# Linear attention in chunks: the product across two chunks by a chunk state instead of by masked scores

## The chip, the cores and the metric

One core of a Trainium2 chip runs the whole program. The metric is the device time of one execution in microseconds, median of several runs. The engines are TensorE (matmuls into PSUM), VectorE, ScalarE and GpSimd; SyncE starts the transfers. They run side by side and meet only through semaphores.

## What is computed

The reference is one transformer block with modulation: `x + ga * attn(LN(x) * (1 + ca) + sa)`, and behind it a gated feed-forward part with its own norm. Batch 4, 256 tokens each, width 512; 32 query heads in 8 groups of 4, each group with one key and value head, head size 128, chunks of 128 tokens. The attention is linear with decays. Per head, with `G` the cumulative sum of the decay exponents in a chunk:

```python
scores = jnp.einsum('bhnid,bhnjd->bhnij', qc, kc)
decay = jnp.where(causal, jnp.exp(G[..., :, None] - G[..., None, :]), 0.0)
y_intra = jnp.einsum('bhnij,bhnjd->bhnid', scores * decay, xc)      # xc = v * dt
k_dec = kc * jnp.exp(Glast - G)[..., None]
cstates = jnp.einsum('bhnjd,bhnje->bhnde', k_dec, xc)
y_inter = jnp.einsum('bhnid,bhnde->bhnie', qc * jnp.exp(G)[..., None], prev)
y = (y_intra + y_inter) / rms * gnorm_w * silu(gate)                # then @ Wo.T
```

A batch has two chunks, so `prev` is zero for chunk 0, and for chunk 1 it is the state of chunk 0. All of it is in float32; large products are split into a high and a low part (three matmuls each).

## The kernel before

A prologue (norm, modulation, decay rates, first projections) ends about 79 us into the span. Then comes the group loop `groups`: for each of 8 groups g, eight steps t = 0 to 7, one for each chunk of each batch (batch b = t // 2, chunk c = t % 2); seven groups run in a hardware loop, and of the last one steps 0 to 3 are the same without the loads for a next group, and steps 4 to 7 are `tail`. A feed-forward block follows. Even steps are chunk 0 of a batch, odd steps chunk 1.

Each engine has its own function `step`, which gives the order of its queue; engines execute strictly in that order, and a wait holds all that is behind it.

TensorE: scores (L664, ps_s), in even steps the cross scores (L684, ps_x: queries of chunk 1 against keys of chunk 0), q_block (12 matmuls, q projection for a later step), out_product (12, ps_o, needs z_hi and z_lo of the step before), in odd steps two transposes of the key (L561), y_product (ps_y: in odd steps first L673, v of chunk 0 times cross in fp32, then three products with the split probabilities), g_block without its last quarter (9), the sum of squares (L691 with sq_hi, L693 with sq_lo, into ps_ss), the rest of g_block (3), and in even steps kv_batch (24 matmuls with 256 columns).

VectorE: probabilities (L1176, four instructions), in odd steps rotate_k, gate, prob_lo, q_cos (L979), in even steps cross_probabilities (L1187: `cross = ps_x * weight * expg`, four instructions), then for t = 1 to 4 of groups with a successor the casts wq_hi and wg_hi of the next weights (L44; at t = 5 wkv_hi), then rotate_q_add into qT (L987, needs q_sin of GpSimd), add_out (L1005, x1 + ps_o), sq_lo (L49), z, the low parts of the weights, normed_z (needs rms), cap, z_lo (L49).

ScalarE: prob_hi, the half swap of q (L757, L758), squares (L856, L857), in odd steps the copy of kT, decays (L787), rms (L862, L865), the gate's exponentials, z_hi, and in even steps copy_v and exp_g (L777).

GpSimd: q_sin (L1327, after the swap), in odd steps v_lo (L49) for the next batch, in even steps the mask on the next decays (L1320, after exp_g).

SyncE loads decays and weights ahead; the change does not touch its queue.

Of the kernel before, what the change touches and what calls it, by code (L numbers as in the profile page):

```python
# [10 lines left out]
P = 128  # L11
B, L, HID = 4, 256, 512
H, KVH, D = 32, 8, 128
CHUNK = 128
# [180 lines left out]
def block_attention(nc, cst, x1, hT_hi, hT_lo, tok, modT, gnorm, ident, modrow, gT_dram,  # L195
                    x_in, cT_in, wmod_in, wq_in, wg_in, wkv_in, wo_in, win_in, rows_in,
                    gnorm_in, cst_in, wgu_in, norm_rows, raw_pair):
    with ExitStack() as ctx:
# [6 lines left out]
        def sem(name):  # L205
# [15 lines left out]
        kT = sb("kT", [P, 2, CPB * CHUNK])  # L221
        expg = sb("expg", [P, GRP, CHUNK])
        scal = sb("scal", [P, NT, 3, GRP])

        kr = sb("kr", [P, CPB, D])
        v = sb("v", [P, 2, CPB, D])
        cross = sb("cross", [P, GRP, CHUNK])

# [15 lines left out]
        future = sb("future", [P, CHUNK])  # L244
        ps_q, ps_g, ps_kv, ps_s, ps_y, ps_x, ps_ss, ps_o = (
            ps(n) for n in ("ps_q", "ps_gt", "ps_kv", "ps_s", "ps_y", "ps_x", "ps_ss", "ps_o"))

# [4 lines left out]
        win, win_hi, win_lo = (w[:].rearrange("p (k h) -> p k h", k=KT) for w in (q_cos, sq_hi, sq_lo))  # L252
        rows = cross[:, 1, 0:2 * H].rearrange("p (r h) -> p r h", r=2)
        rate = cross[:, 1, 2 * H:3 * H]
        cT, sig_c = (cross[:, 2, i * KT * B:(i + 1) * KT * B] for i in range(2))
# [4 lines left out]
        tri = cross[:, 0]  # L260
        hf = dec[:, 1].rearrange("p (s h) c i -> p s (h c) i", s=2)
# [5 lines left out]
                          for i in range(2))  # L267
        ps_zT = ps_gT = [ps_x, ps_ss]

# [12 lines left out]
        norm = Norm(ctx, nc, "1", norm_rows, x1, hT_hi, hT_lo, modT[:, 0], modT[:, 1], ident,  # L282
                    [ps_s, ps_y, ps_x, ps_ss], True, hf)
        norm2 = Norm(ctx, nc, "2", norm_rows, x1, None, None, None, None, None, None, True, None)
# [23 lines left out]
        y_ready = sem("y_ready")  # L308
        x_ready = sem("x_ready")
        ss_ready = sem("ss_ready")  # L310
# [17 lines left out]
        dec_done = sem("dec_done")  # L328
        cross_done = sem("cross_done")
        prob_done = sem("prob_done")  # L330
# [184 lines left out]
        def _(pe):  # L515
# [164 lines left out]

            def cross_scores(g, t):

                b, half = t // 2, t // 4
# [12 lines left out]
            def step(g, t, project, next_batch, next_group):  # L696
                b, c = t // 2, t % 2
                scores(g, t)
                if c == 0:
                    cross_scores(g, t)  # L700
                if project:
                    q_block(g, t)
                out_product(g, t)
                if c == 1 and next_batch:
                    k_turn(g, b)
                y_product(g, t)
                if project:
                    g_block(g, t, 0, KT - 1)
                square_sum(g, t)
                if project:  # L710
                    g_block(g, t, KT - 1, KT)
                if c == 0 and next_batch:
                    kv_batch(g, b)

            def tail(g, t):
# [8 lines left out]
                if c == 0:  # L724
                    cross_scores(g, t)
                    scores(g, t + 1)
# [24 lines left out]
        def _(act):  # L751
# [39 lines left out]
            def copy_v(g, b):  # L791
                act.wait_ge(kv_ready, g * 4 + (b + 2))
                ps_v = ps_kv[:].rearrange("p (c d) -> p c d", c=CPB)[:, :, D:2 * D]
                nc.scalar.activation(v[:, (b + 1) % 2], ps_v, ACT.Copy)
                nc.scalar.activation(v_hi[:, (b + 1) % 2], ps_v, ACT.Copy).then_inc(v_done, 1)
# [56 lines left out]
            def squares(g, t, tail=False):  # L852
# [22 lines left out]
            def step(g, t, project, next_batch, next_group):  # L875
# [3 lines left out]
                squares(g, t)  # L879
                if c == 1:  # L880
                    copy_kT(g, b)
# [9 lines left out]
            def tail(g, t):  # L891
# [4 lines left out]
                if t == 5:  # L896
                    copy_kT(g, b)
                    decays(g, t + 1)
                if t == 4:
                    copy_v(g, b)  # L900
# [15 lines left out]
        def _(dve):  # L916
# [263 lines left out]

            def cross_probabilities(g, t):

                b = t // 2
                dve.wait_ge(x_ready, g * 4 + (b + 1))
                dve.wait_ge(expg_done, g * 4 + (b + 1))
# [35 lines left out]
            def step(g, t, project, next_batch, next_group):  # L1221
# [34 lines left out]
            def tail(g, t):  # L1256
# [7 lines left out]
                gated_y(g, t)  # L1264
                if c == 0:
                    cross_probabilities(g, t)
                if t == 4:
# [47 lines left out]
        def _(pool):  # L1315
# [40 lines left out]
            split_v_lo(0, -1)  # L1356

            def step(g, t, project, next_batch, next_group):
# [368 lines left out]
```

## Time and profile before

| | |
|---|---|
| median of 3 runs | 1125.54 us (1122.88 to 1125.71) |
| profiled execution | 1122.88 us, span 1121.1 us |
| mean granted TensorE clock | 0.983 |
| TensorE busy | 1072.6 us, 96% |
| VectorE, ScalarE, GpSimd busy | 74%, 53%, 22% |

Times in the trace are microseconds from the start of the span. One pass of a matmul is one row; an fp32 matmul has two. Matmuls are pipelined, so their rows overlap, and what one costs is the distance from start to start, not its length. An instruction of another engine that is held after its start shows a longer duration, with no idle time before it. A row's bracket names the idle time before it and what ended it.

### The profile page before, as it was taken

The numbers are of one execution on the slowest core, as the hardware profiler recorded it, in microseconds if no ns is written. First come the engines' busy times: TensorE is split into PE (matmuls) and PEld (weight loads), VectorE is DVE, ScalarE is ACT, GpSimd is POOL, SyncE is SP. The second block draws the span as 40 slices with busy tenths as digits, with TensorE's granted clock in tenths as the row PEclk, the third lists the DMA queues.
The fourth block names the chain that finished last, engine by engine and source line by source line (L and its number), as shares of the span: only waits on it lengthen the run. The fifth ranks groups of instructions, "written<-read, shape, count | busy, mean of one in ns | idle before, by whom it ended". The sixth has DMA issues, their size and how long they took to land. (4 is left out here: it accounts for less than half of the span.)

```text
span 1121.1 us, 14535 instructions
## 1 busy us (share of the span) xinstructions
PE 1072.6 (96%) x4744; PEld 819.8 (73%) x4744; DVE 833.7 (74%) x1560; ACT 597.0 (53%) x1225; POOL 245.0 (22%) x163
## 2 busy tenths in 40 slices
PE   5889999999999999999999999999998959999898
PEld 1657777777777777777777777777775348888676
DVE  5778887888888788878888887888777685343411
ACT  3446666666666666666665666656664334222300
POOL 3412222222222222222222222222222520000000
PEclk9989999999999999999999999999999879999999
DMA  6122301211131023012201310230022231111011
GB/s 221 57 69 65 116 20 37 86 63 19 37 112 37 19 66 121 19 37 78 72 19 37 112 37 19 63 118 24 20 95 106 101 132 39 56 37 57 29 38 37
DMA packets 37464, 70.89 MB, mean 63 GB/s; under 512 B 2936, under 2 KB 19576, under 8 KB 35520
## 3 DMA queue, kind: packets, MB, share of 16 engines
q1 hardware_dynamic: 36720, 70.16, 19.6%
q10 hardware_dynamic: 720, 0.43, 0.1%
q8 instruction: 13, 0.21, 0.1%
q14 instruction: 11, 0.09, 0.0%
HBM read 68.33 MB, written 2.24 MB: 63 GB/s over the span
## 5 line engine op out<-in xcount | busy, mean ns | idle before, releaser
L1327 POOL TENSOR_TENSOR q_sin<-q_sin,cst 128x512 f32<-128x512 f32 x64 | 92.4, 1444 | 349.7 <-ACT q_sin L758 349.6
L1320 POOL TENSOR_TENSOR dec<-dec,future 128x1024 f32<-128x1024 f32 x31 | 78.1, 2521 | 274.0 <-ACT expg L777 274.0
L54 PE MATMUL ps_q<-hT_hi,wq_hi 128*128 128x512 f32 x256 | 126.4, 494 | 3.0 <-DVE q_cos L979 2.2
L856 ACT ACTIVATE work<-ps_y 128x512 f32<-128x512 f32 x64 | 38.3, 599 | 170.1 <-PE ps_y L56 168.0
L54 PE MATMUL ps_o<-wo_hi,z_hi 128*128 128x512 f32 x260 | 103.8, 399 | 3.1 <-DVE z_lo L49 3.1
L54 PE MATMUL ps_gt<-hT_hi,wg_hi 128*128 128x512 f32 x256 | 102.0, 398 | 2.0 <-DVE sg L999 2.0
L56 PE MATMUL ps_o<-wo_hi,z_lo 128*128 128x512 f32 x260 | 103.3, 397 | 0.0
L55 PE MATMUL ps_o<-wo_lo,z_hi 128*128 128x512 f32 x260 | 102.9, 396 | 0.0
L56 PE MATMUL ps_q<-hT_hi,wq_lo 128*128 128x512 f32 x256 | 102.0, 399 | 0.0
L55 PE MATMUL ps_gt<-hT_lo,wg_hi 128*128 128x512 f32 x256 | 101.8, 398 | 0.0
L55 PE MATMUL ps_q<-hT_lo,wq_hi 128*128 128x512 f32 x256 | 101.7, 397 | 0.0
L56 PE MATMUL ps_gt<-hT_hi,wg_lo 128*128 128x512 f32 x256 | 101.7, 397 | 0.0
L1214 DVE TENSOR_TENSOR work<-work,rms 128x512 f32<-128x512 f32 x64 | 44.3, 692 | 52.5 <-ACT rms L865 52.5
L1176 DVE SCALAR_TENSOR_TENSOR work<-ps_s,scal,dec 128x128 f32<-128x128 f32 x240 | 67.5, 344 | 20.7 <-DVE z_lo L49 11.1
L787 ACT ACTIVATE dec<-dec,scal 128x128 f32<-128x128 f32 x256 | 81.8, 402 | 1.8 <-DVE scal L957 1.8
L54 PE MATMUL ps_kv<-wkv_hi,hT_hi 128*128 128x256 f32 x256 | 73.0, 285 | 0.0
L56 PE MATMUL ps_kv<-wkv_hi,hT_lo 128*128 128x256 f32 x256 | 72.4, 283 | 0.0
L55 PE MATMUL ps_kv<-wkv_lo,hT_hi 128*128 128x256 f32 x256 | 72.2, 282 | 0.0
L54 PEld LDWEIGHTS ps_q<-hT_hi,wq_hi 128*128 128x128 f32 x256 | 48.4, 189 | 27.5 <-issue 17.7
L664 PE MATMUL ps_s<-qT,kT 128*128 128x512 f32 x128 | 65.5, 593 | 3.0 <-DVE qT L987 3.0
L55 PEld LDWEIGHTS ps_q<-hT_lo,wq_hi 128*128 128x128 f32 x256 | 48.8, 191 | 23.6 <-issue 14.4
L869 ACT ACTIVATE prob_hi<-work 128x512 fp32r<-128x512 f32 x60 | 38.0, 633 | 50.6 <-DVE work L1176 50.6
(247 smaller groups left out, 2719.0 us busy)
## 6 DMA issues: line engine op xcount, KB each, us to landing
dec<-gT_dram SPq DMA_DIRECT2D x32, 512.0 KB, 5.4
raw_q<-wq_in SPq DMA_DIRECT2D x32, 256.0 KB, 2.7
raw_g<-wg_in SPq DMA_DIRECT2D x32, 256.0 KB, 2.9
raw_o<-wo_in SPq DMA_DIRECT2D x8, 1024.0 KB, 7.3
raw_pair<-wkv_in SPq DMA_DIRECT2D x8, 512.0 KB, 4.5
raw_pair<-wgu_in SPq DMA_DIRECT2D x6, 512.0 KB, 3.2
raw_gu<-wgu_in SPq DMA_DIRECT2D x5, 512.0 KB, 3.3
qT<-wmod_in SPq DMA_DIRECT2D x2, 1024.0 KB, 6.9
```

The costliest lines, as they stand in the source:

```text
L54: pe.matmul(out, w_hi, x_hi, start=first, stop=False)
L55: pe.matmul(out, w_hi, x_lo, start=False, stop=False)
L56: return pe.matmul(out, w_lo, x_hi, start=False, stop=last)
L664: nc.tensor.matmul(ps_s[:].rearrange("p (h i) -> p h i", h=GRP), kT[:, b % 2, c * P:(c + 1) * P], qT[:, half, :, rows_of(t)], start=True, ...
L787: last = nc.scalar.activation(cell, cell, ACT.Exp, bias=scal[:, bn * CPB + c, 0, h:h + 1])
L856: nc.scalar.activation(sq, ps_y[:], ACT.Square).then_inc(sq_done, 1)
L869: nc.scalar.activation(prob_hi[:], prob[:], ACT.Copy).then_inc(phi_done, 1)
L1176: last = nc.vector.scalar_tensor_tensor(dest[:, h], ps_s[:, h * P:(h + 1) * P], scal[:, t, 1, h:h + 1], dec[:, b % 2, h, c], ALU.mult, ALU ...
L1214: nc.vector.tensor_tensor(z[:], z[:], rms[:].rearrange("p (h i) -> p h i", h=GRP), ALU.mult).then_inc(z_done, 1)
L1320: nc.gpsimd.tensor_tensor(cells, cells, future[:].unsqueeze(1).broadcast_to([P, GRP * CPB, CHUNK]), ALU.add).then_inc(mask_done, 1)
L1327: nc.gpsimd.tensor_tensor(q2, q2, sinT, ALU.mult).then_inc(qsin_done, 1)
```

## The change

The contribution of chunk 0 to the outputs of chunk 1 was computed as scores between the chunks, weighted, times v. It is now computed through the state of chunk 0: vw = v * weight for each of the 4 heads (GpSimd), state = keys transposed times vw (TensorE, one matmul with 512 columns), copied from PSUM (ScalarE), and then state times q * exp(G), one matmul with 128 columns for each head. The weighting of the query is a product on GpSimd. v has one buffer instead of two, and copy_v waits for vw_done; expg is replaced by qe with two buffers, and exp_g no longer waits for the cross products. Some small tensors of the prologue lie in vw and state instead of cross; ps_st takes the place of ps_x.

```diff
@@ TensorE
                 if c == 1:
-                    pe.wait_ge(cross_done, g * 4 + (b + 1))
-                    nc.tensor.matmul(ps_y[:], v[:, b % 2, 0], cross[:].rearrange("p h i -> p (h i)"),
-                                     start=True, stop=False)
+                    pe.wait_ge(qe_done, g * 4 + (b + 1))
+                    pe.wait_ge(state_done, g * 4 + (b + 1))
+                    for h in range(GRP):
+                        nc.tensor.matmul(ps_y[:, h * P:(h + 1) * P], state[:, h], qe[:, b % 2, h],
+                                         start=h == 0, stop=False)
...
-            def cross_scores(g, t):
-                nc.tensor.matmul(ps_x[:].rearrange("p (h i) -> p h i", h=GRP),
-                                 kT[:, b % 2, 0:P], qT[:, half, :, rows_of(t + 1)],
-                                 start=True, stop=True).then_inc(x_ready, 1)
+            def chunk_state(g, b):
+                pe.wait_ge(vw_done, g * 4 + (b + 1))
+                nc.tensor.matmul(ps_st[:].rearrange("p (h e) -> p h e", h=GRP), kr[:, 0],
+                                 vw[:], start=True, stop=True).then_inc(st_ready, 1)
...
                 scores(g, t)
-                if c == 0:
-                    cross_scores(g, t)
                 if project:
                     q_block(g, t)
                 out_product(g, t)
                 if c == 1 and next_batch:
                     k_turn(g, b)
                 y_product(g, t)
+                if c == 0:
+                    chunk_state(g, b)
@@ ScalarE
-                if b >= 0:
-                    act.wait_ge(cross_done, g * 4 + (b + 1))
-                nc.scalar.activation(expg[:], dec[:, par, :, 1], ACT.Exp).then_inc(expg_done, 1)
+                nc.scalar.activation(qe[:, par], dec[:, par, :, 1], ACT.Exp).then_inc(expg_done, 1)
...
+            def copy_state(g, b):
+                act.wait_ge(st_ready, g * 4 + (b + 1))
+                nc.scalar.activation(state[:].rearrange("p h e -> p (h e)"), ps_st[:], ACT.Copy)\
+                    .then_inc(state_done, 1)
...
                 squares(g, t)
-                if c == 1:
+                if c == 0:
+                    copy_state(g, b)
+                else:
                     copy_kT(g, b)
                 decays(g, t + 1)
@@ VectorE
-            def cross_probabilities(g, t):
-                for h in range(GRP):
-                    last = nc.vector.scalar_tensor_tensor(
-                        cross[:, h], ps_x[:, h * P:(h + 1) * P], scal[:, t, 2, h:h + 1],
-                        expg[:, h], ALU.mult, ALU.mult)
-                last.then_inc(cross_done, 1)
...
                 rotate_q_cos(g, t)
-                if c == 0:
-                    cross_probabilities(g, t)
@@ GpSimd
-            def split_v_lo(g, b):
+            def weigh_v(g, b):
                 bn = (b + 1) % B
                 pool.wait_ge(v_done, g * 4 + (b + 2))
-                split_lo(nc.gpsimd, v_lo[:, bn % 2], v[:, bn % 2], v_hi[:, bn % 2])\
-                    .then_inc(vlo_done, 1)
+                split_lo(nc.gpsimd, v_lo[:, bn % 2], v[:], v_hi[:, bn % 2]).then_inc(vlo_done, 1)
+                pool.wait_ge(scal_done, g * 4 + (b + 2))
+                nc.gpsimd.tensor_tensor(
+                    vw[:], v[:, 0].unsqueeze(1).broadcast_to([P, GRP, D]),
+                    scal[:, bn * CPB, 2].unsqueeze(2).broadcast_to([P, GRP, D]), ALU.mult)\
+                    .then_inc(vw_done, 1)
+
+            def weigh_q(g, b):
+                bn = (b + 1) % B
+                pool.wait_ge(rope_done, g * 8 + (4 * ((b + 1) // 2) + 4))
+                at = (bn % 2 * CPB + 1) * P
+                nc.gpsimd.tensor_tensor(qe[:, bn % 2], qe[:, bn % 2], qT[:, bn // 2, :, at:at + P],
+                                        ALU.mult).then_inc(qe_done, 1)
...
                 if project:
                     rotate_q_sin(g, t)
                 if c == 1 and next_batch:
-                    split_v_lo(g, b)
-                if c == 0 and next_batch:
-                    mask(g, b)
+                    weigh_v(g, b)
+                if c == 0:
+                    weigh_q(g, b - 1)
+                    if next_batch:
+                        mask(g, b)
```

In `tail`, chunk_state takes the place of cross_scores behind y_product, copy_state comes behind squares, and the cross products leave VectorE's queue.

## Rows read from the trace of the kernel before

**Rows 1.** The page of the profile, busy time of each engine over the span.
```profile
PE 1072.6 (96%) x4744; PEld 819.8 (73%) x4744; DVE 833.7 (74%) x1560; ACT 597.0 (53%) x1225; POOL 245.0 (22%) x163
```

**Rows 2.** Groups by line: count, busy us, mean ns, idle before.
```profile
L1187 DVE SCALAR_TENSOR_TENSOR cross<-ps_x,scal,expg 128x128 f32<-128x128 f32 x128 | 35.7, 341 | 0.0
...
L856 ACT ACTIVATE work<-ps_y 128x512 f32<-128x512 f32 x64 | 38.3, 599 | 170.1 <-PE ps_y L56 168.0 <-DVE z_lo L49 2.1
```

**Rows 3.** Timeline of TensorE, steps t = 0, 1, 3 and 4: start us, us, engine, line.
```profile
491.01 1.02 PE L664 MATMUL ps_s<-qT,kT 128*128 128x512 f32 x2
...
491.87 1.02 PE L684 MATMUL ps_x<-qT,kT 128*128 128x512 f32 x2
...
501.34 0.40 PE L693 MATMUL ps_ss<-sq_lo,ones_r 128*128 128x512 f32 x1
...
502.27 0.28 PE L54 MATMUL ps_kv<-wkv_hi,hT_hi 128*128 128x256 f32 x1
...
505.02 0.28 PE L56 MATMUL ps_kv<-wkv_hi,hT_lo 128*128 128x256 f32 x1
...
505.14 1.02 PE L664 MATMUL ps_s<-qT,kT 128*128 128x512 f32 x2
...
515.69 0.39 PE L693 MATMUL ps_ss<-sq_lo,ones_r 128*128 128x512 f32 x1
...
531.03 1.02 PE L664 MATMUL ps_s<-qT,kT 128*128 128x512 f32 x2
...
542.51 1.02 PE L664 MATMUL ps_s<-qT,kT 128*128 128x512 f32 x2
...
553.02 0.51 PE L693 MATMUL ps_ss<-sq_lo,ones_r 128*128 128x512 f32 x1
...
556.93 1.02 PE L664 MATMUL ps_s<-qT,kT 128*128 128x512 f32 x2
```

**Rows 4.** Timeline of VectorE, steps t = 7, 0, 1, 3 and 4.
```profile
486.49 1.13 DVE L987 TENSOR_TENSOR qT<-q_cos,q_sin 128x512 f32<-128x512 f32 x1 [0.65 <-POOL q_sin L1327]
...
500.32 0.69 DVE L49 TENSOR_TENSOR sq_lo<-work,sq_hi 128x512 fp32r<-128x512 f32 x1 [0.28 <-ACT sq_hi L857]
...
514.74 0.68 DVE L49 TENSOR_TENSOR sq_lo<-work,sq_hi 128x512 fp32r<-128x512 f32 x1
...
537.28 0.92 DVE L44 CAST wq_hi<-raw_q 128x512 fp32r<-128x512 f32 x1
...
538.12 0.95 DVE L44 CAST wg_hi<-raw_g 128x512 fp32r<-128x512 f32 x1
...
540.57 0.69 DVE L49 TENSOR_TENSOR sq_lo<-work,sq_hi 128x512 fp32r<-128x512 f32 x1 [0.31 <-ACT sq_hi L857]
...
549.38 1.11 DVE L1187 SCALAR_TENSOR_TENSOR cross<-ps_x,scal,expg 128x128 f32<-128x128 f32 x4
...
550.42 0.41 DVE L44 CAST wq_hi<-raw_q 128x512 fp32r<-128x512 f32 x1
...
552.28 0.68 DVE L49 TENSOR_TENSOR sq_lo<-work,sq_hi 128x512 fp32r<-128x512 f32 x1
```

**Rows 5.** Timeline of GpSimd in the same steps.
```profile
486.35 0.72 POOL L49 TENSOR_TENSOR v_lo<-v,v_hi 128x256 fp32r<-128x256 f32 x1
...
497.17 1.28 POOL L1327 TENSOR_TENSOR q_sin<-q_sin,cst 128x512 f32<-128x512 f32 x1 [10.10 <-ACT q_sin L758]
...
511.76 1.18 POOL L49 TENSOR_TENSOR v_lo<-v,v_hi 128x256 fp32r<-128x256 f32 x1
...
537.87 0.92 POOL L49 TENSOR_TENSOR v_lo<-v,v_hi 128x256 fp32r<-128x256 f32 x1
...
548.82 1.29 POOL L1327 TENSOR_TENSOR q_sin<-q_sin,cst 128x512 f32<-128x512 f32 x1 [10.04 <-ACT q_sin L758]
```

**Rows 6.** Table of waits: us in total, times, longest us.
```profile
ACT rms L862 <- PE ps_ss L693: 19.5, 33, 2.5
...
PE ps_y L54 <- DVE prob_lo L49: 3.6, 2, 2.4
```

More of the change, by code:

```diff
@@ L221, in block_attention @@
         kT = sb("kT", [P, 2, CPB * CHUNK])
-        expg = sb("expg", [P, GRP, CHUNK])
+        qe = sb("qe", [P, 2, GRP, CHUNK])
         scal = sb("scal", [P, NT, 3, GRP])
         kr = sb("kr", [P, CPB, D])
-        v = sb("v", [P, 2, CPB, D])
-        cross = sb("cross", [P, GRP, CHUNK])
+        v = sb("v", [P, CPB, D])
+        vw = sb("vw", [P, GRP, D])
+        state = sb("state", [P, GRP, D])
         work = sb("work", [P, GRP, CHUNK])
@@ L244, in block_attention @@
         future = sb("future", [P, CHUNK])
-        ps_q, ps_g, ps_kv, ps_s, ps_y, ps_x, ps_ss, ps_o = (
-            ps(n) for n in ("ps_q", "ps_gt", "ps_kv", "ps_s", "ps_y", "ps_x", "ps_ss", "ps_o"))
+        ps_q, ps_g, ps_kv, ps_s, ps_y, ps_st, ps_ss, ps_o = (
+            ps(n) for n in ("ps_q", "ps_gt", "ps_kv", "ps_s", "ps_y", "ps_st", "ps_ss", "ps_o"))
         silu_c = sb("silu_c", [P, KT * B])
         win, win_hi, win_lo = (w[:].rearrange("p (k h) -> p k h", k=KT) for w in (q_cos, sq_hi, sq_lo))
-        rows = cross[:, 1, 0:2 * H].rearrange("p (r h) -> p r h", r=2)
-        rate = cross[:, 1, 2 * H:3 * H]
-        cT, sig_c = (cross[:, 2, i * KT * B:(i + 1) * KT * B] for i in range(2))
+        rows = vw[:, 1, 0:2 * H].rearrange("p (r h) -> p r h", r=2)
+        rate = vw[:, 1, 2 * H:3 * H]
+        cT, sig_c = (vw[:, 2, i * KT * B:(i + 1) * KT * B] for i in range(2))
         z1, za, zs, zs2, zq, gdec = (
@@ L259, in block_attention @@
         zT = gT = [sq[0:H], rms[0:H]]
-        tri = cross[:, 0]
+        tri = state[:, 0]
         hf = dec[:, 1].rearrange("p (s h) c i -> p s (h c) i", s=2)
@@ L267, in block_attention @@
                           for i in range(2))
-        ps_zT = ps_gT = [ps_x, ps_ss]
+        ps_zT = ps_gT = [ps_st, ps_ss]
         wmod[GA] = raw_o
@@ L282, in block_attention @@
         norm = Norm(ctx, nc, "1", norm_rows, x1, hT_hi, hT_lo, modT[:, 0], modT[:, 1], ident,
-                    [ps_s, ps_y, ps_x, ps_ss], True, hf)
+                    [ps_s, ps_y, ps_st, ps_ss], True, hf)
         norm2 = Norm(ctx, nc, "2", norm_rows, x1, None, None, None, None, None, None, True, None)
@@ L308, in block_attention @@
         y_ready = sem("y_ready")
-        x_ready = sem("x_ready")
+        st_ready = sem("st_ready")
         ss_ready = sem("ss_ready")
@@ L328, in block_attention @@
         dec_done = sem("dec_done")
-        cross_done = sem("cross_done")
+        vw_done = sem("vw_done")
+        qe_done = sem("qe_done")
+        state_done = sem("state_done")
         prob_done = sem("prob_done")
@@ L679, in y_product @@
                                c == 0, True).then_inc(y_ready, 1)
-            def cross_scores(g, t):
-                b, half = t // 2, t // 4
-                nc.tensor.matmul(ps_x[:].rearrange("p (h i) -> p h i", h=GRP),
-                                 kT[:, b % 2, 0:P], qT[:, half, :, rows_of(t + 1)],
-                                 start=True, stop=True).then_inc(x_ready, 1)
+            def chunk_state(g, b):
+                pe.wait_ge(vw_done, g * 4 + (b + 1))
+                nc.tensor.matmul(ps_st[:].rearrange("p (h e) -> p h e", h=GRP), kr[:, 0],
+                                 vw[:], start=True, stop=True).then_inc(st_ready, 1)
             def square_sum(g, t):
@@ L724, in tail @@
                 if c == 0:
-                    cross_scores(g, t)
+                    chunk_state(g, b)
                     scores(g, t + 1)
@@ L792, in copy_v @@
                 act.wait_ge(kv_ready, g * 4 + (b + 2))
+                if b >= 0:
+                    act.wait_ge(vw_done, g * 4 + (b + 1))
                 ps_v = ps_kv[:].rearrange("p (c d) -> p c d", c=CPB)[:, :, D:2 * D]
-                nc.scalar.activation(v[:, (b + 1) % 2], ps_v, ACT.Copy)
+                nc.scalar.activation(v[:], ps_v, ACT.Copy)
                 nc.scalar.activation(v_hi[:, (b + 1) % 2], ps_v, ACT.Copy).then_inc(v_done, 1)
@@ L898, in tail @@
                     decays(g, t + 1)
+                if c == 0:
+                    copy_state(g, b)
                 if t == 4:
@@ L1179, in probabilities @@
                 last.then_inc(prob_done, 1)
-            def cross_probabilities(g, t):
-                b = t // 2
-                dve.wait_ge(x_ready, g * 4 + (b + 1))
-                dve.wait_ge(expg_done, g * 4 + (b + 1))
-                for h in range(GRP):
-                    last = nc.vector.scalar_tensor_tensor(
-                        cross[:, h], ps_x[:, h * P:(h + 1) * P], scal[:, t, 2, h:h + 1],
-                        expg[:, h], ALU.mult, ALU.mult)
-                last.then_inc(cross_done, 1)
             def split_prob_lo(g, t, tail=False):
@@ L1264, in tail @@
                 gated_y(g, t)
-                if c == 0:
-                    cross_probabilities(g, t)
                 if t == 4:
@@ L1355, in _ @@
                     nc.gpsimd.memset(x1[:], 0.0).then_inc(zeros_done, 1)
-            split_v_lo(0, -1)
+            weigh_v(0, -1)
             def step(g, t, project, next_batch, next_group):
@@ L1363, in step @@
                 if c == 1 and next_batch:
-                    split_v_lo(g, b)
-                if c == 0 and next_batch:
-                    mask(g, b)
+                    weigh_v(g, b)
+                if c == 0:
+                    weigh_q(g, b - 1)
+                    if next_batch:
+                        mask(g, b)
             def tail(g, t):
```

## The prediction

> **What bounds the kernel now.** I read the page first, for who is busy: TensorE is at 96% of the span, VectorE at 74%, ScalarE at 53%, GpSimd at 22% [rows 1]. So nothing is won by relieving VectorE as such; what counts is TensorE's own work and the few places where it waits. The timeline of TensorE shows those. In the group loop a step starts with the scores matmul (L664). Step t = 0 lasts 505.14 - 491.01 = 14.13 us, while step t = 4, with the same matmuls, lasts 556.93 - 542.51 = 14.42 us [rows 3]. The table of waits does not show this: the matmul ends are modelled and overlap. The place is the second half of the sum of squares (L693), which needs sq_lo from VectorE. In t = 0 it starts 10.33 us into the step, in t = 4 10.51 us, 0.06 us after sq_lo ended (552.28 + 0.68 = 552.96), and another 0.10 us is lost behind it [rows 3, 4]. The reader is to see this: sq_lo is the hand-over at which VectorE can stop TensorE, and the distance is small. In t = 0 it ended at 501.01, 0.33 us before its use; in t = 1 at 515.42 against 515.69 [rows 3, 4]. From that comes the rule of this sum: an end of sq_lo at E costs TensorE E + 0.06 + 0.10 - N, where N is the start that TensorE's own work allows.
>
> Behind it hang the rms, z, z_lo and the probabilities of the next step, so a late sq_lo moves VectorE's next step by as much as TensorE's, and stalls of successive steps add.
>
> **What GpSimd does to VectorE.** The timelines of both side by side show it. At t = 7 VectorE's add into qT starts at 486.49 while GpSimd runs v_lo until 487.07; it takes 1.13 us instead of 0.68 and ends 0.55 us after v_lo [rows 4, 5]. At t = 3 the cast wq_hi takes 0.92 us, the next, wg_hi, 0.95; the same cast takes 0.41 at t = 4 [rows 4]. Between them GpSimd's v_lo (537.87, 0.92 us, against 0.72 at 486.35) had its turn [rows 5]. So operations of VectorE that read two SBUF tensors, and its casts, exclude GpSimd's tensor operations, and of two that want to run, the waiting one goes next. By the Trainium skill, SBUF — State Buffer, section "Who interferes with whom", the two engines exclude each other in this way, and an instruction of VectorE with at most one SBUF input stays out of this. By that rule add_out (which reads ps_o) is never held and sq_lo is; the sum would not change by it, but the rival without blocking would be excluded.
>
> **The change part by part.**
>
> TensorE, removed and added 512-column products: cross_scores goes, chunk_state comes, both fp32 with 512 columns and one weight tile: 491.87 - 491.01 = 0.86 us each way [rows 3], net nothing. It moves from ahead of q_block to behind y_product, still ahead of L693, so N stays 10.33 us in even steps.
>
> TensorE, the product into ps_y: one fp32 matmul with 512 columns (0.86) becomes four with 128 columns and their own weights, each two passes, so eight passes. Their price is not in the trace. From below: the same column work, 0.86, so nothing. From the nearest row with a weight load per short matmul: the 24 of kv_batch start (505.02 - 502.27) / 23 = 0.120 us apart [rows 3], 8 x 0.12 = 0.96. From above: every weight load exposed, mean 819.8 / 4744 = 0.173 us [rows 1], 8 x 0.173 = 1.38 more. I take 0.96, since the kv passes are loaded and streamed in the same rhythm: +0.10 per batch, 32 batches, +3.1 us. TensorE: Matmul & The Clock Gate of the Trainium skill (Part 3, "The mechanism" and "What overlaps and what doesn't") lets a weight load overlap running matmuls only in other row groups. By that rule all eight loads would be exposed, and the change would cost 44 us more; the kv rows disagree, since a 0.173 us load and a matmul fit in 0.120 us.
>
> ScalarE: copy_state adds a 128x512 evacuation, 0.60 us as in L856 [rows 2], 19 us in all. It stands between squares and decays of even steps, whose next consumer, the rms, often waits for ps_ss (33 times, 19.5 us) [rows 6]; and since y_product comes 0.86 us earlier without cross_scores, its squares do too. Cost nothing; without that cover it would be up to 0.6 us for each of 32 batches, 19 us.
>
> VectorE: four cross products of 0.34 us go from even steps [rows 2], 1.04 us of its time (549.38 to 550.42) [rows 4], 33 us in all. In t = 0 and 6 VectorE then only waits for q_sin.
>
> GpSimd: each batch gains weigh_q and the product vw, both 128x512. Nearest row: q_sin, 128x512, 1.28 us [rows 5], so 82 us in all. From above, v_lo's 0.72 us for half the columns, twice, 1.44. GpSimd has the time; the question is what it excludes. weigh_q stands right behind q_sin in even steps, where GpSimd's next instruction starts before VectorE has taken the signal (v_lo 486.35, qT 486.49) [rows 4, 5]. The mask behind it waits for the end of the step anyway.
>
> - t = 0: q_sin ends at 498.45, weigh_q at 499.70. The add into qT ends 0.55 later, add_out (0.60 from start to start, as the steps between 550.42 and 552.28 give) follows, sq_lo ends at 501.46 instead of 501.01. Cost 501.46 + 0.16 - 501.34 = 0.28 us. t = 6 has the same order: 0.28.
> - t = 4: without cross the cast waits for the end of q_sin (548.82 + 1.29 = 550.11) instead of starting at 550.42; then cast, weigh_q, cast, add, add_out. sq_lo moves by -0.31 + 1.24 = +0.93, and it has no slack: 0.93 us. t = 2 is alike: 0.93.
> - t = 1: v_lo (511.76, 1.18) ends at 512.94, the cast wq_hi, then due, goes, then vw for 1.24, then wg_hi. sq_lo ends at 516.66; cost 516.66 + 0.16 - 515.69, less 0.11 because TensorE itself comes later, 1.02 us.
> - t = 3: wg_hi ends at 539.07, vw at 540.29, the add 0.55 later at 540.84, add_out, sq_lo at 542.05; it was 541.26. With N 10.55 us into the step as in t = 1 (531.03 + 10.55) [rows 3], cost 0.52 us.
> - t = 5 and 7: the add is waiting when v_lo ends and goes first, vw falls under add_out and is over when sq_lo comes: nothing.
>
> Sum per group 0.28 + 1.02 + 0.93 + 0.52 + 0.93 + 0 + 0.28 + 0 = 3.96 us; seven groups 27.7. The four normal steps of the last group load no heads: 0.6. In the tail VectorE is ahead of TensorE (two waits for prob_lo, 3.6 us) [rows 6], and two sets of cross products go from there: -2.0. All: 27.7 + 0.6 + 3.1 - 2.0 = +29.4 us. The profiled execution took 1122.9 us (span 1121.1 and 1.8 around it); it becomes 1152. The median of the runs, 1125.5, lies 2.7 above the profiled one, so a median of up to 1155 would be no contradiction.
>
> **Rivals.**
>
> - Only weigh_q hurts: vw finds a gap or VectorE's casts go first in t = 1 and 3. For it: order between the two is read from few rows. 1152.3 - 7 x 1.54 = 1141.5.
> - No added blocking, the side of faster. VectorE's even step is 1.04 us shorter, the 0.28 us stalls of t = 2 and 4 vanish (-3.9 in seven groups), +3.1 for the passes, -2.0 in the tail: 1122.9 - 2.8 = 1120.1. It decides if weigh_q holds VectorE for less than about 0.3 us, as when the add into qT took its turn before it. Against it: 486.35 and 486.49, and in t = 2 and 4 weigh_q is in the path in either order.
> - The eight passes expose their weight loads: 1.38 x 32 = 44 us more, 1196; half of them 1174.
> - GpSimd's products with a repeated or strided input cost 1.44 us and not 1.28: 0.16 more in six steps of each group, 1159.
>
> **How the numbers follow.** My forecast with its last variant (1146 to 1162) gets 0.60, weigh_q alone 0.18, no added blocking 0.12, exposed weight loads 0.06, the rest, something still slower in ScalarE's order, 0.04. A measurement of this kernel tells about 0.3% (3.4 us) from no change; 1120 lies 2.8 to 5.4 us below the two bases, so its 0.12 is split: faster 0.08, within 0.3% 0.07 with what of the second rival shrinks, slower 0.85. The range goes from 1130 (stalls a quarter of the sum) to 1168 and leaves out the third case and most of the fourth.
>
> **What would show it.** Step lengths between scores: about 14.4 (t = 0, 6), 12.6 (t = 1), 15.1 to 15.3 (t = 2, 4), 12.1 (t = 3), 11.6 (t = 5, 7). The add into qT takes about 1.8 us in t = 0 and 6; one of the casts 1.6 us in t = 1, 2 and 4; L693 starts right behind sq_lo in six steps of eight. The four products into ps_y take 0.96 us together. ScalarE's rms still waits for ps_ss. I am wrong if the qT add of t = 0 starts before weigh_q, if the eight passes are further apart than 0.13 us, or if steps grow with sq_lo on time.

## The result and the profile after

The changed kernel takes 1146.16 us (median of 4, 1145.55 to 1146.24), the kernel before beside it 1125.62 us (4 runs, 1122.88 to 1126.54). The ratio is 1.0182, 95% interval 1.017 to 1.0195: 20.5 us slower. The forecast was 1152 us with a range of 1130 to 1168.

The profiled execution has a span of 1146.1 us, 25.0 more than before. Busy time from the page, to be held against [rows 1]:

```profile
PE 1084.5 (95%) x4936; PEld 836.9 (73%) x4936; DVE 855.0 (75%) x1432; ACT 612.4 (53%) x1257; POOL 328.4 (29%) x227
```

TensorE is busy for 11.9 us more and GpSimd for 83.4 us more. VectorE lost four products a batch and yet is busy for 21.3 us more: the first sign that its instructions are held.

The timeline of TensorE, from step t = 7 of one group into t = 0, 1, 2, 3 of the next and to the start of t = 4 (L667 is scores, L697 the second half of the sum of squares, L678 the product of the state and qe), against [rows 3]:

```profile
501.25 1.06 PE L678 MATMUL ps_y<-qe,state 128*128 128x128 f32 x8
...
506.09 1.02 PE L667 MATMUL ps_s<-qT,kT 128*128 128x512 f32 x2
...
516.59 0.50 PE L697 MATMUL ps_ss<-sq_lo,ones_r 128*128 128x512 f32 x1
...
520.48 1.02 PE L667 MATMUL ps_s<-qT,kT 128*128 128x512 f32 x2
...
531.68 0.50 PE L697 MATMUL ps_ss<-sq_lo,ones_r 128*128 128x512 f32 x1 [0.44 <-DVE sq_lo L49]
...
532.71 1.02 PE L667 MATMUL ps_s<-qT,kT 128*128 128x512 f32 x2
...
543.88 0.50 PE L697 MATMUL ps_ss<-sq_lo,ones_r 128*128 128x512 f32 x1 [0.70 <-DVE sq_lo L49]
...
547.79 1.02 PE L667 MATMUL ps_s<-qT,kT 128*128 128x512 f32 x2
...
559.57 1.02 PE L667 MATMUL ps_s<-qT,kT 128*128 128x512 f32 x2
```

| step t | 0 | 1 | 2 | 3 | 4 | 5 | 6 | 7 |
|---|---|---|---|---|---|---|---|---|
| before, us | 14.13 | 11.48 | 14.41 | 11.48 | 14.42 | 11.48 | 14.13 | 11.48 |
| after, us | 14.39 | 12.24 | 15.06 | 11.75 | 15.07 | 11.51 | 14.40 | 11.50 |
| forecast, us | 14.4 | 12.6 | 15.1 to 15.3 | 12.1 | 15.1 to 15.3 | 11.6 | 14.4 | 11.6 |

Each length is the distance of two starts of the scores matmul. The sum of the differences is 2.91 us a group, 20.4 us in seven groups. The reader is to see the brackets behind L697: the waits now show even in a view that hides most of them. The table of waits (engine, waiting tile and line, releaser: total us, count, longest) has them too, against [rows 6]:

```profile
PEld ps_ss L697 <- DVE sq_lo L49: 32.4, 47, 1.1
```

VectorE in the same steps (L1000 is the add into qT), against [rows 4]:

```profile
513.64 1.69 DVE L1000 TENSOR_TENSOR qT<-q_cos,q_sin 128x512 f32<-128x512 f32 x1 [0.74 <-POOL q_sin L1325]
...
528.57 1.26 DVE L44 CAST wg_hi<-raw_g 128x512 fp32r<-128x512 f32 x1
...
539.59 1.01 DVE L44 CAST wq_hi<-raw_q 128x512 fp32r<-128x512 f32 x1
...
540.52 1.51 DVE L44 CAST wg_hi<-raw_g 128x512 fp32r<-128x512 f32 x1
...
543.15 0.68 DVE L49 TENSOR_TENSOR sq_lo<-work,sq_hi 128x512 fp32r<-128x512 f32 x1
...
555.75 1.52 DVE L1000 TENSOR_TENSOR qT<-q_cos,q_sin 128x512 f32<-128x512 f32 x1
```

and GpSimd (L1325 q_sin, L1343 weigh_q, L1333 vw), against [rows 5]:

```profile
513.50 1.29 POOL L1343 TENSOR_TENSOR qe<-qe,qT 128x512 f32<-128x512 f32 x1
...
528.26 1.28 POOL L1333 TENSOR_TENSOR vw<-v,scal 128x512 f32<-128x512 f32 x1
...
539.02 1.29 POOL L1325 TENSOR_TENSOR q_sin<-q_sin,cst 128x512 f32<-128x512 f32 x1 [9.48 <-ACT q_sin L762]
...
540.27 1.47 POOL L1343 TENSOR_TENSOR qe<-qe,qT 128x512 f32<-128x512 f32 x1
...
555.50 1.22 POOL L1333 TENSOR_TENSOR vw<-v,scal 128x512 f32<-128x512 f32 x1
```

At t = 0 the add into qT (513.64) and weigh_q (513.50) overlap, and the add takes 1.69 us instead of 0.68. At t = 1 the cast wg_hi of 528.57 waits for vw (528.26) and takes 1.26 us. At t = 2 the cast wg_hi of 540.52 is held from one side by weigh_q until 541.74 and takes 1.51 us instead of 0.41. At t = 3 the add (555.75) waits for vw. In each case sq_lo follows late, and L697 starts right behind it (543.88, sq_lo ending at 543.83); the same distance of 0.06 us stands at t = 0 to 4 and at t = 6, six steps of eight, as the prediction said.

Where the 25.0 us of the two spans went: the start of the group loop is 2.16 us later (81.00 against 78.84); the first seven groups take 21.71 more (742.92 against 721.21), of it 20.4 by the table and 1.3 because the very first step takes 15.78 us instead of 14.22; the last group's steps 0 to 3 take 1.08 more; the rest, tail and feed-forward block, 0.05. The first two of these go with TensorE's granted clock in the one profiled execution. The first step of the loop in each kernel, before and after (the stretch, its length, the busy time of TensorE, its weight loads, VectorE, ScalarE and GpSimd, the granted clock, then the transfers):

```profile
78.84:93.06 14.22, 14.22 (x69) 11.44 (x70) 9.82 (x21) 8.89 (x19) 1.30 (x1) 1.00 0.47 147
...
81.00:96.78 15.78, 15.78 (x69) 12.44 (x70) 10.63 (x17) 9.49 (x20) 3.37 (x3) 0.89 0.44 133
```

The clock is 1.00 in the first and 0.89 in the second, and between 60 us and the loop it is 0.91 and 0.84. The kernels before_memset and product_early below have the prologue of before unchanged, and first steps of 15.81 and 15.91 us at 0.89; v_vector has the prologue of the changed kernel, and 14.21 us at 1.00. So these 3.5 us are not shown to be the change's; without them the spans differ by 21.5 us, near the 20.5 of the medians.

### The profile page after: what moved, and what is told of

The parts are those of the page before. It is cut to its first block and busy times, and to the rows that moved or that the text cites. A ratio compares the mean times of both kernels' runs of the same rounds, so it can differ in the third digit from the quotient of the medians.

```text
span 1146.1 us, 14892 instructions
## 1 busy us (share of the span) xinstructions
PE 1084.5 (95%) x4936; PEld 836.9 (73%) x4936; DVE 855.0 (75%) x1432; ACT 612.4 (53%) x1257; POOL 328.4 (29%) x227
## 5 line engine op out<-in xcount | busy, mean ns | idle before, releaser
L1325 POOL TENSOR_TENSOR q_sin<-q_sin,cst 128x512 f32<-128x512 f32 x64 | 92.1, 1439 | 319.4 <-ACT q_sin L762 319.3
L54 PE MATMUL ps_q<-hT_hi,wq_hi 128*128 128x512 f32 x256 | 126.6, 495 | 1.6 <-DVE q_cos L992 1.6
L54 PE MATMUL ps_gt<-hT_hi,wg_hi 128*128 128x512 f32 x256 | 114.6, 448 | 3.6 <-DVE sg L1012 3.6
L54 PE MATMUL ps_o<-wo_hi,z_hi 128*128 128x512 f32 x260 | 104.2, 401 | 3.1 <-DVE z_lo L49 3.1
L55 PE MATMUL ps_o<-wo_lo,z_hi 128*128 128x512 f32 x260 | 103.1, 397 | 0.0
L55 PE MATMUL ps_gt<-hT_lo,wg_hi 128*128 128x512 f32 x256 | 101.9, 398 | 0.0
L55 PE MATMUL ps_q<-hT_lo,wq_hi 128*128 128x512 f32 x256 | 101.5, 397 | 0.0
L1000 DVE TENSOR_TENSOR qT<-q_cos,q_sin 128x512 f32<-128x512 f32 x64 | 73.8, 1153 | 17.6 <-POOL q_sin L1325 17.6
L54 PE MATMUL ps_kv<-wkv_hi,hT_hi 128*128 128x256 f32 x256 | 73.2, 286 | 0.0
L55 PE MATMUL ps_kv<-wkv_lo,hT_hi 128*128 128x256 f32 x256 | 72.6, 284 | 0.0
L871 ACT ACTIVATE rms<-ps_ss,eps_col 128x512 f32<-128x512 f32 x64 | 44.1, 689 | 50.8 <-PE ps_ss L697 50.1
L667 PE MATMUL ps_s<-qT,kT 128*128 128x512 f32 x128 | 65.8, 595 | 4.0 <-DVE qT L1000 4.0
L54 PEld LDWEIGHTS ps_q<-hT_hi,wq_hi 128*128 128x128 f32 x256 | 48.5, 189 | 25.5 <-issue 16.6
```

Source lines behind the costliest of these rows:

```text
L54: pe.matmul(out, w_hi, x_hi, start=first, stop=False)
L55: pe.matmul(out, w_hi, x_lo, start=False, stop=False)
L667: nc.tensor.matmul(ps_s[:].rearrange("p (h i) -> p h i", h=GRP), kT[:, b % 2, c * P:(c + 1) * P], qT[:, half, :, rows_of(t)], start=True, ...
L871: nc.scalar.activation(rms[:], ps_ss[:], ACT.Ln, bias=eps_col[:], scale=1.0 / D)\
L1000: nc.vector.tensor_tensor(qT[:, half, j], q_cos[:], q_sin[:], ALU.add)\
L1325: nc.gpsimd.tensor_tensor(q2, q2, sinT, ALU.mult).then_inc(qsin_done, 1)
```

## The experiments

Theory 1: operations of GpSimd and VectorE exclude each other, GpSimd's two new products hold VectorE's casts and adds, sq_lo comes late, TensorE waits. Rivals: TensorE's own narrow products, ScalarE's copy of the state, GpSimd's or VectorE's load as such. All ratios are to the kernel before, run in turn on the same chip (medians 1125.2 to 1126.0).

**q_early.** weigh_q stands ahead of q_sin.

```diff
-                if project:
-                    rotate_q_sin(g, t)
...
                 if c == 0:
+                    if project:
+                        pool.wait_ge(zlo_done, g * 8 + (t + 1))
                     weigh_q(g, b - 1)
+                if project:
+                    rotate_q_sin(g, t)
```

> In the even steps GpSimd's weigh_q stands ahead of q_sin instead of behind it, and waits until z_lo of the step before is done, so that it runs while VectorE reads ps_s for the probabilities. Theory 1, exclusion (VectorE's adds and casts are held by GpSimd's product, sq_lo comes late, TensorE waits at the second half of the sum of squares): all even steps fall to TensorE's own 14.13 us, from 14.39, 15.06, 15.07 and 14.40, that is 2.4 us in each of seven groups, 17 us, about 1129 us; odd steps stay at 12.24, 11.51, 11.75 and 11.50. Theory 2, the cost is TensorE's own new products or ScalarE's copy of the state: nothing changes, 1146 us.

Measured 1129.95 us, ratio 1.0035 [1.0022, 1.0047]: 16.2 us of the 20.5 are gone by moving one instruction. Steps t = 2 and 3 in its timeline, with weigh_q now at the start of t = 2:

```profile
426.80 1.29 POOL L1343 TENSOR_TENSOR qe<-qe,qT 128x512 f32<-128x512 f32 x1 [6.44 <-DVE z_lo L49]
...
423.53 1.02 PE L667 MATMUL ps_s<-qT,kT 128*128 128x512 f32 x2
...
437.65 1.02 PE L667 MATMUL ps_s<-qT,kT 128*128 128x512 f32 x2
...
449.42 1.02 PE L667 MATMUL ps_s<-qT,kT 128*128 128x512 f32 x2
```

14.12 and 11.77 us: the even step is TensorE's own, the odd one has kept its wait.

**v_vector.** vw is formed by VectorE between prob_lo and q_cos of the even step; copy_v waits for vlo_done as well.

```diff
@@ GpSimd, weigh_v
-                pool.wait_ge(scal_done, g * 4 + (b + 2))
-                nc.gpsimd.tensor_tensor(vw[:], ...
@@ VectorE, step
                 split_prob_lo(g, t)
+                if c == 0:
+                    weigh_v(g, b)
                 rotate_q_cos(g, t)
@@ VectorE, tail
                     guard_gate(0)
+                if c == 0:
+                    weigh_v(g, b)
                 gated_y(g, t)
```

> The product vw goes from GpSimd to VectorE, in the even step between prob_lo and q_cos, where VectorE is idle for 0.53 us; weigh_q stays behind q_sin. Theory 1, exclusion: steps t = 1 and 3 fall from 12.24 and 11.75 to 11.5 us, even steps rise by at most 0.1 us each, in all 4 to 7 us less, 1139 to 1142 us. Theory 2, TensorE's products or ScalarE's copy: odd steps stay, and VectorE's 0.6 us more comes on top, 1146 us or more. Theory 3, VectorE is simply short of time: its load rises by 19 us, and the kernel is slower than 1146 us.

Measured 1139.86 us, ratio 1.0138 [1.0114, 1.0161], 6.3 us less than the changed kernel. Steps t = 2 and 3:

```profile
419.77 1.02 PE L667 MATMUL ps_s<-qT,kT 128*128 128x512 f32 x2
...
434.85 1.02 PE L667 MATMUL ps_s<-qT,kT 128*128 128x512 f32 x2
...
446.36 1.02 PE L667 MATMUL ps_s<-qT,kT 128*128 128x512 f32 x2
```

15.08 and 11.51 us: now it is the odd step that is free. VectorE got 0.6 us more work in each batch and the kernel became faster, so its load as such is not the cause.

**both_moved.** Both edits.

> weigh_q early and vw on VectorE, both edits together. Theory 1, exclusion: the two gains add, even steps 14.13, odd steps 11.5 us, 17 and 7 us less, 1121 to 1124 us, at or a little below the kernel before. Theory 2, TensorE's products or ScalarE's copy: about 1146 us, and any part of the cost that is theirs remains over 1125 us.

Measured 1124.39 us, ratio 0.9988 [0.9975, 1.0000]. All steps behind the first are 14.13 or 14.14 and 11.51 or 11.52 us, so nothing of the cost is left in the group loop. That TensorE's and ScalarE's new work is all still there excludes both as its bearers.

**before_narrow.** The kernel before with four narrow products.

```diff
-                    nc.tensor.matmul(ps_y[:], v[:, b % 2, 0], cross[:].rearrange("p h i -> p (h i)"),
-                                     start=True, stop=False)
+                    for h in range(GRP):
+                        nc.tensor.matmul(ps_y[:, h * P:(h + 1) * P], v[:, b % 2, 0], cross[:, h],
+                                         start=h == 0, stop=False)
```

> The kernel before, with only its fp32 product of v and cross split into four matmuls with 128 columns, each with its own load of the same weights, as the change has it. My prediction: 0.10 us for each of 32 batches, 1129 us. By the profile of the changed kernel, where the eight passes took 0.81 us: 0.02 to 0.03 us each, 1126 to 1127 us. Theory 2 (TensorE's narrow products carry the cost): up to 20 us more, 1146 us.

Measured 1126.65 us, ratio 1.0006 [0.9994, 1.0017]. The odd steps are 11.51 us instead of 11.48, 0.03 us a batch. The wide product of the kernel before and the row L55 behind it, then the same in before_narrow:

```profile
177.14 1.02 PE L673 MATMUL ps_y<-cross,v 128*128 128x512 f32 x2
...
178.24 0.39 PE L55 MATMUL ps_y<-prob_lo,v_hi 128*128 128x512 f32 x1
...
177.92 1.06 PE L674 MATMUL ps_y<-cross,v 128*128 128x128 f32 x8
...
179.05 0.39 PE L55 MATMUL ps_y<-prob_lo,v_hi 128*128 128x512 f32 x1
```

L55 follows 1.10 us behind the wide product and 1.13 us behind the narrow ones, hence the 0.03. Each of the eight passes is shown 0.275 us long, so they start (1.06 - 0.275) / 7 = 0.112 us apart, 0.90 us for the eight; the two wide ones, shown 0.59 us long, start 1.02 - 0.59 = 0.43 apart, 0.86 for both. The 0.81 us of the expectation is the distance to the row L54, which is shown starting 0.03 us behind the last pass, before that pass's columns are through; it is too short.

**before_product.** The kernel before and one product more on GpSimd behind q_sin, which nobody reads.

```diff
                     rotate_q_sin(g, t)
+                    if c == 0:
+                        nc.gpsimd.tensor_tensor(spare[:].rearrange("p (b i) -> p b i", b=2),
+                                                cosT, sinT, ALU.mult)
```

> The kernel before with one edit: in the even steps GpSimd forms a further 128x512 product, of two constant tables into a tensor that nobody reads, right behind q_sin. TensorE, ScalarE and VectorE have exactly the instructions of before. Theory 1, exclusion: VectorE's next cast or add is held for the rest of that product, step t = 0 and 6 about 14.4 us, t = 2 and 4 about 15.2 us (cross products still there), 2.1 us in each of seven groups and 0.5 in the last, about 1141 us. Theory 2 (TensorE's products or ScalarE's copy carry the cost) and a theory by which GpSimd's work is hidden: no change, 1126 us.

Measured 1141.52 us, ratio 1.014 [1.0119, 1.016]: 15.5 us for 30 idle products of 1.29 us. GpSimd, VectorE and TensorE at t = 0 and t = 2:

```profile
508.91 1.29 POOL L1365 TENSOR_TENSOR spare<-cst 128x512 f32<-128x512 f32 x1
...
534.96 1.29 POOL L1365 TENSOR_TENSOR spare<-cst 128x512 f32<-128x512 f32 x1
...
509.26 1.49 DVE L988 TENSOR_TENSOR qT<-q_cos,q_sin 128x512 f32<-128x512 f32 x1
...
535.30 1.23 DVE L44 CAST wq_hi<-raw_q 128x512 fp32r<-128x512 f32 x1
...
527.39 1.02 PE L665 MATMUL ps_s<-qT,kT 128*128 128x512 f32 x2
...
538.72 0.51 PE L694 MATMUL ps_ss<-sq_lo,ones_r 128*128 128x512 f32 x1 [0.85 <-DVE sq_lo L49]
...
542.63 1.02 PE L665 MATMUL ps_s<-qT,kT 128*128 128x512 f32 x2
```

The add of t = 0 takes 1.49 us, the cast of t = 2 1.23, L694 (the second half of the sum of squares here) waits 0.85 us, the step takes 15.24 us, and 14.41 at t = 0.

**product_early.** The same product ahead of q_sin.

```diff
                 if project:
+                    if c == 0:
+                        pool.wait_ge(zlo_done, g * 8 + (t + 1))
+                        nc.gpsimd.tensor_tensor(spare[:].rearrange("p (b i) -> p b i", b=2),
+                                                cosT, sinT, ALU.mult)
                     rotate_q_sin(g, t)
```

> The same idle product as in before_product, but ahead of q_sin and after z_lo of the step before, where VectorE reads ps_s. The same work for GpSimd at another time. Theory 1, exclusion by time overlap: no change, 1126 us, steps as before (14.13, 11.5, 14.42, 11.5). If it is GpSimd's load or any general contention that costs: as before_product, 1141 us.

Measured 1128.04 us, ratio 1.0019 [1.0005, 1.0033]. Step t = 4 is 14.42 us as before, with the product inside it:

```profile
447.08 1.30 POOL L1365 TENSOR_TENSOR spare<-cst 128x512 f32<-128x512 f32 x1 [6.99 <-DVE z_lo L49]
...
443.82 1.02 PE L665 MATMUL ps_s<-qT,kT 128*128 128x512 f32 x2
...
458.24 1.02 PE L665 MATMUL ps_s<-qT,kT 128*128 128x512 f32 x2
```

The same work costs 2 us there and 15.5 us behind q_sin. The 2 us are not in the steps of the loop behind the first, which are those of before. Its profile, whose span is 4.4 us longer than that of before, has 2.6 us of this ahead of the loop and 1.7 us in the first step, at the lower granted clocks named above (0.84 and 0.89), which other kernels show without this product. Whether the 2 us between the medians are the same is not shown.

**before_memset** and **memset_832.** At the place of before_product, a memset of 512 or 832 columns.

```diff
                     rotate_q_sin(g, t)
+                    if c == 0:
+                        nc.gpsimd.memset(spare[:], 0.0)
```

> As before_product, at the same place behind q_sin, but a memset of 128x512, which only writes and reads nothing. Theory 1 in the form that only reads of SBUF by GpSimd exclude VectorE's two-input operations, while casts are excluded by either: t = 0 and 6 stay at 14.13 us, t = 2 and 4 rise by what the memset reaches beyond the start of the first cast, 0.4 us behind q_sin, 0 to 0.8 us each, 1126 to 1137 us. Theory 1 in the form that any operation of GpSimd excludes both: t = 0 and 6 rise too if the memset is longer than 0.4 us.

> As before_memset, with 832 columns instead of 512, so that at the rate of before_memset (0.53 us for 512) it lasts about 0.86 us and reaches 0.5 us into VectorE's add into qT at t = 0 and 6 and into its first cast at t = 2 and 4. If only GpSimd's reads hold VectorE's two-input operations: the add keeps 0.68 us. If casts are held by writes as well: wq_hi takes about 0.8 us at t = 2 and 4, and these steps 14.8 us, 5 to 6 us in all, 1131 us. If casts are not held by writes either: no change, 1126 us. If every operation of GpSimd holds both: the add takes about 1.1 us too.

Measured 1126.63 us, ratio 1.0005 [0.9995, 1.0015], with 512 columns; it lasts 0.53 us and is over before it reaches far into VectorE's next instruction. With 832 columns 1130.76 us, ratio 1.0038 [1.002, 1.0056]. At t = 0 and t = 2 of memset_832:

```profile
506.46 0.80 POOL L1365 MEMSET spare<- 128x832 f32 x1
...
532.23 0.79 POOL L1365 MEMSET spare<- 128x832 f32 x1
...
506.83 0.69 DVE L988 TENSOR_TENSOR qT<-q_cos,q_sin 128x512 f32<-128x512 f32 x1
...
532.60 0.70 DVE L44 CAST wq_hi<-raw_q 128x512 fp32r<-128x512 f32 x1
```

The memset of 506.46 ends at 507.26, the add of 506.83 runs into it for 0.43 us and keeps 0.69. The cast of 532.60 is held until the memset's end (533.02) and takes 0.70. So a write alone holds VectorE's cast and not its two-input add, while a GpSimd operation that reads holds both.

**moved_tail.** both_moved, with vw of the tail where it delays nobody.

```diff
                     split_prob_lo(g, t, True)
+                    weigh_v(g, b)
                     add_out(g, t)
                     guard_gate(0)
-                if c == 0:
-                    weigh_v(g, b)
                 gated_y(g, t)
+                if t == 5:
+                    weigh_v(g, b + 1)
```

> As both_moved, with vw of the last group's steps 4 to 7 placed where VectorE is idle and TensorE does not wait for it: at t = 4 right behind prob_lo instead of behind the modulation's gate, at t = 6 in step 5 behind z. In both_moved TensorE waited 3.7 and 0.7 us there. By theory 1 nothing else is left of the cost in the group loop (all steps 14.13 and 11.51): both_moved's 1124.4 less 3.5 to 4.4, 1120 to 1121 us, ratio to before 0.995 to 0.996. If those waits are covered by others: 1124 us.

Measured 1120.09 us (7 runs, 1119.80 to 1125.98), ratio 0.9954 [0.9939, 0.997]: the fastest version, 26 us below the changed kernel and 0.5% below the kernel before. Step t = 4, and VectorE's cast and sq_lo in it:

```profile
443.72 1.02 PE L667 MATMUL ps_s<-qT,kT 128*128 128x512 f32 x2
...
457.86 1.02 PE L667 MATMUL ps_s<-qT,kT 128*128 128x512 f32 x2
...
450.60 1.00 DVE L44 CAST wq_hi<-raw_q 128x512 fp32r<-128x512 f32 x1
...
453.05 0.68 DVE L49 TENSOR_TENSOR sq_lo<-work,sq_hi 128x512 fp32r<-128x512 f32 x1
```

sq_lo ends at 453.73, and TensorE's own order needs it at 443.72 + 10.33 = 454.05. The cast still takes 1.00 us, held by q_sin; without the cross products there is room for it. Of the 5.9 us between the medians (1120.09 and 1125.98) the step lengths explain about 2.9: the seven groups take 719.91 us against 721.21, with a first step that is 1.55 us longer at the lower clock. The tail is as before. Where the other 3 us are is not shown; the seven runs lie 6.2 us apart.

**copy_in_four** and **moved_copy_in_four.** ScalarE's copy of the state in four instructions, in the changed kernel and in moved_tail.

```diff
-                nc.scalar.activation(state[:].rearrange("p h e -> p (h e)"), ps_st[:], ACT.Copy)\
-                    .then_inc(state_done, 1)
+                for h in range(GRP):
+                    last = nc.scalar.activation(state[:, h], ps_st[:, h * P:(h + 1) * P], ACT.Copy)
+                last.then_inc(state_done, 1)
```

> The changed kernel, with ScalarE's copy of the state (one instruction of 0.61 us) made by four, one for each head, about 1.3 us together by the distance of the four decays (1.28 us). It raises the suspected cost of ScalarE by 0.7 us in each of 32 batches. Theory 1: ScalarE waits there for the sum of squares anyway (about 0.7 us at t = 0, more at t = 2 and 4), no change, 1146 us. Theory 2 (ScalarE's copy is in the path): up to 22 us more.

> The fastest version so far (moved_tail, 1120 us), with the copy of the state in four as in copy_in_four. Here nothing is late any more that could cover ScalarE's work, so this shows the cover of the copy itself. If the place between squares and decays has room for 0.7 us more even with TensorE never waiting: 1120 us. If the cover of 0.3 to 0.5 us is used up: 0.2 to 0.4 us for each even step, 6 to 12 us more, 1126 to 1132 us.

Measured 1145.30 us, ratio 1.017 [1.0144, 1.0195], and 1121.56 us, ratio 0.9967 [0.9954, 0.9981]. Neither differs from its own original (1146.16; 1120.09) beyond the intervals, and the steps are the same in both (14.41, 12.24, 15.08, 11.77; 14.13, 11.52). The test is weaker than was expected of it. The four copies take 0.63 us from the first start to that of the decays (514.49 to 515.12), where the one takes 0.48 (514.41 to 514.89), so only 0.15 us was added to each even step, not 0.7. What shows the cover better is ScalarE's own wait in moved_tail, at t = 4, behind the copy and the decays:

```profile
454.49 0.69 ACT L872 ACTIVATE rms<-ps_ss,eps_col 128x512 f32<-128x512 f32 x1 [0.69 <-PE ps_ss L697]
```

It still idles for 0.69 us there, and for 0.5 with the four copies: the copy is covered also where TensorE never waits.

One kernel more, memset_long with 848 columns, did not fit into SBUF and gave no result; memset_832 took its place. What stood on record for it:

> As before_memset, with 848 columns instead of 512, so that at the rate of before_memset (0.53 us for 512) it lasts about 0.88 us and reaches 0.5 us into VectorE's add into qT at t = 0 and 6 and into its first cast at t = 2 and 4. If only GpSimd's reads hold VectorE's two-input operations: the add keeps 0.68 us. If casts are held by writes as well: wq_hi takes about 0.8 us at t = 2 and 4, and these steps 14.8 us, 5 to 6 us in all, 1131 us. If casts are not held by writes either: no change, 1126 us. If every operation of GpSimd holds both: the add takes about 1.1 us too.

## Why the prediction was right, and where its sizes were off

**The mechanism** was as forecast: sq_lo is the hand-over, GpSimd's products hold VectorE's casts and adds, and the stalls of the steps add. q_early, v_vector, both_moved, before_product and product_early show it, taken away, added, and moved in time. The rival "only weigh_q hurts" is out: v_vector gains 6.3 us. "No added blocking" is out by the rows of t = 0.

**t = 0, 5, 6, 7** came out as forecast within 0.1 us (0.26 and 0.27 us of stall, forecast 0.28; none at t = 5 and 7).

**t = 1, 2, 3, 4** were too large: 0.76, 0.65, 0.27 and 0.65 us of step length against 1.12, 0.9, 0.6 and 0.9 with the passes. Two terms of the chain of held instructions were mis-sized.

The first is vw, which I priced by q_sin at 1.24 to 1.28 us. Where nothing of VectorE holds it, it takes 1.04 us (893.79 in the rows on the tail below, and 846.08 at t = 1 of the last group); its longer rows are held ones. At t = 1 it starts at 528.26, the cast wq_hi ends at 528.65, and vw 0.89 us after that; at t = 3 the cast wg_hi ends at 555.83 and vw again 0.89 us later. The rival in which a product with a repeated input costs 1.44 us had the sign wrong.

The second is that I let each held instruction take its full distance of 0.33 us (cast) or 1.24 us (product) after the one that held it. The rows show that a held instruction ends 0.12 to 0.15 us sooner after its release than its own length: a cast of 0.41 us after 0.29 (540.60 behind q_sin's end at 540.31), an add of 0.68 us after 0.54 (515.33 behind 514.79), weigh_q of 1.28 us after 1.14 (541.74 behind 540.60), vw after 0.89. So some part of an instruction passes while it waits; which part is not shown. At t = 2 it is 1.64 us from q_sin's end to the start of the add (541.95) for what I summed as 0.33 + 1.24 + 0.33 = 1.90.

By the step lengths the two are 1.1 us a group, 8 us in all, of which the size of vw, 0.24 us in t = 1 and 3, makes 3.4.

**The eight passes** were forecast at 0.10 us a batch by the kv rows, 3.1 us. They cost 0.03, 1 us (before_narrow). The rival of exposed weight loads is out: the passes start 0.112 us apart, while a load of theirs is shown 0.19 us long. That is against the sentence in "What overlaps and what doesn't" of TensorE: Matmul & The Clock Gate of the Trainium skill, as the prediction gives it: here loads of all row groups overlap the matmuls ahead of them. The other section that the prediction names, "The mechanism", also lets a load into the background weight buffer go ahead of running matmuls, and these rows do not contradict that.

**The tail** was forecast at -2.0 us and gave nothing. At t = 5 y_product starts 1.24 us sooner after its scores (893.38 - 885.16 = 8.22 us against 9.46), but the next scores only 0.31 us sooner (17.24 against 17.55). GpSimd, VectorE and TensorE of the changed kernel, then the matmuls of the modulation at the same place in before (L582) and product_early (L583):

```profile
893.79 1.04 POOL L1333 TENSOR_TENSOR vw<-v,scal 128x512 f32<-128x512 f32 x1
...
894.00 1.10 DVE L985 TENSOR_TENSOR kr<-q_cos 128x256 f32<-128x256 f32 x1
...
895.20 0.66 PE L564 MATMUL ps_kv<-cst,kr 128*128 128x128 f32 x2 [0.78 <-issue]
895.79 6.11 PE L585 MATMUL ps_q<-qT,silu_c 128*4 128x512 f32 x8
...
871.65 5.62 PE L582 MATMUL ps_q<-qT,silu_c 128*4 128x512 f32 x8
...
875.97 4.09 PE L583 MATMUL ps_q<-qT,silu_c 128*4 128x512 f32 x8
```

Part of the gain goes to the same holding: vw holds VectorE's kr, which takes 1.10 us instead of 0.42, and the transposes (L564), which need kr, start 0.10 us behind its end after 0.78 us of idle time. So the eight matmuls behind them start 0.8 us sooner, not 1.24. The remaining 0.5 us lie within these eight, and are not shown to be the change's: they take 5.62 us before, 6.11 after and 4.09 in product_early, whose tail has the code of before. In all three TensorE had waited 2.2 to 2.4 us for prob_lo just ahead, and from 9.4 us into the step to its end the granted clock is 0.62, 0.60 and 0.77: the eight begin at the lower level (1.2 GHz), where they start 0.85 us apart, and end at the higher (2.4 GHz), 0.43 us apart; how many run at the lower differs. One execution of each does not tell what the tail is worth. The other wait for prob_lo, 1.18 us at t = 6, is 1.18 us after the change too; prob_lo stands ahead of the cross products in VectorE's queue, and I had read this wait as one that they cause. The same holding that I had priced in the loop was left out of the tail.

**ScalarE's copy** at nothing was right, for the reason given: ScalarE waits for the sum of squares behind it, 0.69 us even in moved_tail. Making it longer by 0.15 us had no effect.

**Sum.** 27.7 for the stalls became 19.5, or 20.4 with the passes, which the step table holds; +0.6 for the last group became 1.1; +3.1 for the passes became 1; -2.0 for the tail became 0. That the total came within 9 us is partly luck: the stalls and passes were too dear by 10 us, the tail and the last group too cheap by 2.5.

The rule of SBUF — State Buffer of the Trainium skill (section "Who interferes with whom") that one SBUF input keeps an instruction of VectorE free, outside its 2-port modes, is borne out: add_out takes 0.67 to 0.69 us in every step, also where it runs beside vw (502.61 beside 502.10 to 503.59). The prediction left the exception out; casts fall under it, and these have one SBUF input and are held. Its finer part, that an instruction with two SBUF inputs is held only by a GpSimd instruction that reads, while casts are held by writes too, is what memset_832 shows (0.69 us for the add, 0.70 for a cast that takes 0.41).

## What to carry to other kernels

Work moved to an idle engine is not free if that engine excludes the busy one: GpSimd at 22% had room for 82 us of products, and 16 us of the loss went by moving one of them some 4 us earlier (at t = 2 from 7.56 to 3.27 us into the step). Look for the hand-over with the least slack (here sq_lo into the sum of squares), list what may run beside the instructions ahead of it, and put a GpSimd operation where VectorE reads PSUM. Price an instruction by a row in which nothing holds it: of vw's 32 rows half are longer than 1.4 us, and its own length is 1.04. When held instructions follow each other, take off what each saves while it waits, here 0.12 to 0.15 us.

## What was not expected of the hardware

Eight fp32 passes with 128 columns, each with its own weights, take 0.112 us each, though a weight load is shown 0.19 us long; the same columns as two wide passes take 0.108 us for each 128. An instruction of VectorE or GpSimd that is held by the other ends 0.12 to 0.15 us sooner after its release than it would take alone. On GpSimd the product vw, v with one value for each head, takes 1.04 us for 512 columns and weigh_q, a product of two full tensors, 1.28; a memset of 512 columns takes 0.53 us and one of 832 0.79. After a wait of 2.4 us of TensorE the same eight matmuls took 4.09 us in one execution and 5.62 in another, by how soon the granted clock came back.
